# Vision tower with a mixture of experts: float32 products instead of products of high and low parts

**Profiler page.** The page is one execution under the profiler, slowest core; times in us unless marked ns, Lnnn a source line. Parts: engine busy times, 40 slices in busy tenths (PEclk is TensorE's granted clock), DMA queues, the critical chain, the costliest instruction groups (busy, mean ns, idle before and its releaser), DMA issues.

```text
span 561.7 us, 6268 instructions
## 1 busy us (share of the span) xinstructions
PE 412.9 (74%) x1925; PEld 308.9 (55%) x1925; DVE 456.7 (81%) x656; ACT 356.1 (63%) x411; POOL 138.5 (25%) x181
## 2 busy tenths in 40 slices
PE   2457776777687778687766655988549889999994
PEld 1335453555465556555443333988537566677653
DVE  5459996999799998999888784325699989999996
ACT  2289996999799979999398887002224634443431
POOL 8000000000000000050204320002663446676565
PEclk9869998999989998999888775999959989999999
DMA  7969465727574666637300000477000000000001
GB/s 246 230 178 240 111 195 156 200 77 195 147 198 127 173 170 177 192 158 142 49 1 1 1 0 1 76 121 105 4 0 1 2 19 20 15 5 20 20 19 40
DMA packets 78096, 53.76 MB, mean 96 GB/s; under 512 B 29254, under 2 KB 77078, under 8 KB 77846
## 3 DMA queue, kind: packets, MB, share of 16 engines
q1 hardware_dynamic: 77126, 52.92, 37.2%
q10 hardware_dynamic: 944, 0.53, 0.3%
HBM read 51.11 MB, written 5.47 MB: 101 GB/s over the span
## 4 chain that ended last, share of the span: by engine, by line
DVE 35%; ACT 18%; SPq 17%; PE 14%; issue 9%; DMA 5%; POOL 1%; DVEq 0%; POOLq 0%; ACTq 0%
SPq L247 15%; DVE ring_lo L1266 12%; ACT ring_hi L1141 8%; DVE arena L788 8%; PE ps L1551 5%; ACT arena L1187 5%; DMA arena<-in_x_dram 3%; ACT ring_hi L1130 3%; PE ps L954 2%; DVE arena L1352 2%; SPq L270 2%; DMA arena<-toeplitz_copies 2%; PE ps L956 1%; PE ps L955 1%; PE ps L1459 1%
## 5 line engine op out<-in xcount | busy, mean ns | idle before, releaser
L1266 DVE TENSOR_TENSOR ring_lo<-arena,ring_hi 84x2048 fp32r<-84x2048 f32 x56 | 214.2, 3861 | 30.3 <-ACT ring_hi L1141 16.3
L1141 ACT ACTIVATE ring_hi<-arena 84x2048 fp32r<-84x2048 f32 x42 | 161.0, 3897 | 19.0 <-DMA arena<-in_x_dram 11.7
L1459 PE MATMUL ps<-ring_lo,w_hi 128*128 128x512 f32 x224 | 68.1, 426 | 52.3 <-DVE ring_lo L1266 52.3
L1453 PE MATMUL ps<-ring_hi,w_hi 128*128 128x512 f32 x224 | 91.6, 409 | 18.5 <-ACT ring_hi L1130 12.4
L1453 PE MATMUL ps<-ring_hi,w_lo 128*128 128x512 f32 x224 | 90.7, 405 | 0.0
L1459 PEld LDWEIGHTS ps<-ring_lo,w_hi 128*128 128x128 f32 x224 | 38.3, 190 | 81.2 <-DVE ring_lo L1266 76.1
L788 DVE COPY_PREDICATED arena<-arena,ps 128x512 f32<-128x512 int32 x99 | 72.2, 734 | 7.5 <-ACT arena L618 0.7
L954 PE MATMUL ps<-w_hi,ring_hi 128*128 128x512 f32 x132 | 59.5, 451 | 7.5 <-DVE arena L788 7.5
L1065 POOL MEMSET arena<- 64x1024 f32 x8 | 7.3, 950 | 229.9 <-DVE ring_lo L1266 229.9
L1453 PEld LDWEIGHTS ps<-ring_hi,w_hi 128*128 128x128 f32 x224 | 44.2, 197 | 30.7 <-ACT ring_hi L1130 13.4
L1130 ACT ACTIVATE ring_hi<-arena 84x2048 fp32r<-84x2048 f32 x14 | 54.2, 3917 | 10.8 <-DMA arena<-in_x_dram 9.2
(11 more groups left out here) (172 smaller groups left out, 590.7 us busy)
## 6 DMA issues: line engine op xcount, KB each, us to landing
arena<-in_x_dram SPq DMA_DIRECT2D x192, 196.0 KB
arena<-toeplitz_copies SPq DMA_DIRECT2D x48, 128.0 KB, 3.9
toeplitz_copies<-toeplitz_rows SPq DMA_DIRECT2D x1, 3072.0 KB
out_dram<-h SPq DMA_DIRECT2D x14, 128.0 KB, 2.4
arena<-in_L_tok_W_dram SPq DMA_DIRECT2D x1, 1176.0 KB, 6.4
con<-in_constants_dram SPq DMA_DIRECT2D x1, 297.5 KB, 3.2
arena<-in_L_attn_W_proj_dram ACTq DMA_DIRECT2D x1, 256.0 KB, 6.6
arena<-in_L_attn_W_filt_dram ACTq DMA_DIRECT2D x1, 192.0 KB, 6.9
```

The lines of the kernel that those rows point to most:

```text
L1141: act.activation(hi_chunk[0:ROWS, r], x_chunk[0:ROWS, u, :, k * CK:(k + 1) * CK], ACT.Copy).then_inc(high_parts_ready, 1)
L1266: dve.tensor_tensor(lo_chunk[0:ROWS, r], x_chunk[0:ROWS, u, :, k * CK:(k + 1) * CK], hi_chunk[0:ROWS, r].bitcast(F32), ALU.subtract).then_ ...
L1453: ins = pe.matmul(ps[:, u, :], w[:, a:a + HID], ring_hi[:, r, j * GT:(j + 1) * GT], start=(k == 0 and j == 0 and w is w_hi), stop=False)
L1459: ins = pe.matmul(ps[:, u, :], w_hi[:, a:a + HID], ring_lo[:, r, j * GT:(j + 1) * GT], start=False, stop=(k == NCK - 1 and j == CK - 1))
```

**Timings so far.**

| | before |
|---|---|
| median of 3 runs | 562.87 us |
| the profiled execution: its own time, its span | 563.67 us, 561.7 us |
| busy: TensorE, VectorE, ScalarE, GpSimd | 412.9, 456.7, 356.1, 138.5 us |
| ScalarE's copies of pieces, 56, mean of one | 3.90 and 3.92 us |
| VectorE's subtractions of pieces, 56, mean of one | 3.86 us |
| ScalarE's first copy of a piece of groups 0, 2, 4, 6 | 30.15, 90.94, 150.23, 209.47 us |
| traffic into the arena while groups 2 to 4 are loaded | about 190 to 200 GB/s |
| last expert weight stored, at | 272.6 us |
| ScalarE's first move of a projection, first product of the convolution, at | 279.4, 347.4 us |
| ScalarE's stores of the rows of 512 tokens, from the second group of 512 on, begin at | 282.02, 291.14, 299.91, 309.07, 318.01, 327.14 us |
| 120 to 180 us: TensorE, VectorE, ScalarE busy | 45.9, 55.1, 54.2 of 60 us |
| 425 to 490 us: TensorE, VectorE, ScalarE busy | 57.3, 59.4, 32.0 of 65 us |

**Reference program.**

```python
h = tokens(x) @ W + b;  h = concat(class_token, h) * pos_embed
n = layernorm(h)
x4 = einsum('btw,wvs->btvs', n, W_proj)            # 128 -> 4 x 128
y = x4[..., 0]
for i in range(3):
    y = causal_convolution(y, filter[..., i]) * x4[..., i + 1]
h = h + y
n = layernorm(h)
logits = n @ switch_w.T + switch_b                 # 16 experts
route = argmax(softmax(logits));  p = max(softmax(logits))
place = how many tokens before this one took the same expert
out = where(place < capacity, n @ expert_w[route].T + expert_b[route], n) * p
return h + out
```

**Change tried.** High and low parts are gone. The ring of four slots holds whole pieces in float32; ScalarE copies the even pieces of a group, VectorE the odd ones, and each patch column has one float32 product. The load of a group waits until TensorE has used the last even piece of the group that had the slot. The weights are held once, the expert weights are stored by VectorE before the last two groups. Projections read the tokens themselves, so the rows, which overwrite the tokens, are stored after them: at the end of ScalarE's turn, and the statistics are read from PSUM. Logits and experts have one product each.

```diff
-        ring_hi = sb("ring_hi", [P, 2, CK * GT], F32R)
-        ring_lo = sb("ring_lo", [P, 2, CK * GT], F32R)
-        w_hi = sb("w_hi", [P, PATCH * HID + 4 * HID], F32R)
-        w_lo = sb("w_lo", [P, PATCH * HID + 4 * HID], F32R)
+        ring = sb("ring", [P, 4, CK * GT])
+        w_patch = sb("w_patch", [P, PATCH * HID])
+        w_rest = sb("w_rest", [P, 4 * HID + E * HID + E])
...
+        NS, NV = (NCK + 1) // 2, NCK // 2
+
+        def scalar_slot(k):
+            return k // 2 % 2
+
+        def vector_slot(u, k):
+            return 2 + (u * NV + k // 2) % 2
+
+        def columns(slot):
+
+            return ring[0:ROWS, slot].rearrange("p (j t) -> p t j", j=CK)
+
+        def moving(slot, j):
+            return ring[0:ROWS, slot, j * GT:(j + 1) * GT]
...
-                act.activation(ring_of(ring_hi, n, 0, NB), turned(n), ACT.Copy).then_inc(normed_high_ready, 1)
+                act.activation(ring_of(n, 0, NB), turned(n), ACT.Copy).then_inc(turned_tokens_stored, 1)
...
-            def low_parts(n):
-                dve.wait_ge(normed_high_ready, rank(n) + 1)
-                dve.tensor_tensor(ring_of(ring_lo, n, 0, NB), turned(n), ring_of(ring_hi, n, 0, NB).bitcast(F32),
-                                  ALU.subtract).then_inc(normed_low_ready, 1)
...
-                    x_h, x_l = (ring_of(q, n, k, k + 1) for q in (ring_hi, ring_lo))
-                    o = ps[:, lg_bank(n), k * E:(k + 1) * E]
-                    pe.matmul(o, x_h, w_hi[:, a:a + E], start=True, stop=False)
-                    pe.matmul(o, x_h, w_lo[:, a:a + E], start=False, stop=False)
-                    ins = pe.matmul(o, x_l, w_hi[:, a:a + E], start=False, stop=True)
+                    ins = pe.matmul(ps[:, lg_bank(n), k * E:(k + 1) * E], ring_of(n, k, k + 1), w_switch, start=True, stop=True)
...
-                    o, a = ps[:, g, :], g * EG * HID
-                    pe.matmul(o, x_h, w_hi[:, a:a + EG * HID], start=True, stop=False)
-                    pe.matmul(o, x_h, w_lo[:, a:a + EG * HID], start=False, stop=False)
-                    pe.matmul(o, x_l, w_hi[:, a:a + EG * HID], start=False, stop=True).then_inc(expert_groups_computed, 1)
+                    pe.matmul(ps[:, g, :], ring_of(n, k, k + 1), w_experts[:, g * EG * HID:(g + 1) * EG * HID], start=True, stop=True
+                              ).then_inc(expert_groups_computed, 1)
...
-                    sp.wait_ge(low_parts_ready, (i * 2 + u - 1) * NCK)
+                    sp.wait_ge(scalar_pieces_used, (i * 2 + u - 1) * NS)
                     load_images(sp, i * 2 + u, u)
...
-            for n in range(NG + 1):
-                src = tokens_of(n)
-                w = src.shape[1]
-                pool.wait_ge(token_high_ready, n + 1)
...
-                        next(work, None)
+            for _ in pool_carry(pool):
+                pass
...
             for u in range(2):
-                for k in range(NCK):
-                    n = u * NCK + k
-                    if k == 0:
-                        act.wait_ge(images_loaded[u], X_LOADED)
+                act.wait_ge(images_loaded[u], X_LOADED)
+                for k in range(0, NCK, 2):
+                    n = u * NS + k // 2
                     if n >= 2:
-                        act.wait_ge(high_parts_used, n - 1)
-                        act.wait_ge(low_parts_ready, n - 1)
-                    act.activation(hi_chunk[0:ROWS, n % 2], x_chunk[0:ROWS, u, :, k * CK:(k + 1) * CK], ACT.Copy
-                                   ).then_inc(high_parts_ready, 1)
+                        act.wait_ge(scalar_pieces_used, n - 1)
+                    act.activation(columns(scalar_slot(k)), x_chunk[0:ROWS, u, :, k * CK:(k + 1) * CK], ACT.Copy
+                                   ).then_inc(pieces_by_scalar, 1)
             with act.Fori(1, NG // 2) as i:
                 for u in range(2):
-                    for k in range(NCK):
-                        n0 = i * (2 * NCK) + (u * NCK + k)
-                        r = (u * NCK + k) % 2
-                        if k == 0:
...
-                act.activation(ring_hi[:, n % 2, 0:src.shape[1]], src, ACT.Copy).then_inc(token_high_ready, 1)
+                    act.wait_ge(images_loaded[u], i * X_LOADED + X_LOADED)
+                    for k in range(0, NCK, 2):
+                        act.wait_ge(scalar_pieces_used, i * (2 * NS) + (u * NS + k // 2 - 1))
+                        act.activation(columns(scalar_slot(k)), x_chunk[0:ROWS, u, :, k * CK:(k + 1) * CK], ACT.Copy
+                                       ).then_inc(pieces_by_scalar, 1)
+
 
             def by_row(n):
                 src = tokens_of(n)
-                act.wait_ge(tokens_turned, n + 1)
-                act.wait_ge(token_low_ready, n + 1)
+                act.wait_ge(variances_ready, n + 1)
+                act.wait_ge(projected, 1 + n * NB)
                 act.activation(src, ps[:, TR_BANKS[n % 2], 0:src.shape[1]], ACT.Copy).then_inc(tokens_stored_by_row, 1)
 
...
-            act.wait_ge(prepared_by_vector, V_CLS)
-            high(0)
-            act.wait_ge(tokens_ready, NG)
-            high(1)
-            by_row(0)
-            by_row(1)
             deviations(0)
             deviations(1)
-
-            high(2)
+            by_row(0)
             for n in range(1, NG + 1):
                 move(n, 0)
                 if n < NG:
-                    by_row(n + 1)
+                    deviations(n + 1)
                 move(n, 2)
-                if n + 2 <= NG:
-                    high(n + 2)
-                if n < NG:
-                    deviations(n + 1)
                 if not by_vector(n, 3):
                     move(n, 3)
-
+                by_row(n)
...
+            def piece(u, k):
+                dve.tensor_copy(columns(vector_slot(u, k)), x_chunk[0:ROWS, u, :, k * CK:(k + 1) * CK]
+                                ).then_inc(pieces_by_vector, 1)
+
+            def two_groups(i):
+                for u in range(2):
+                    dve.wait_ge(images_loaded[u], i * X_LOADED + X_LOADED)
+                    for k in range(1, NCK, 2):
+                        dve.wait_ge(vector_pieces_used, i * (2 * NV) + (u * NV + k // 2 - 1))
+                        piece(u, k)
+                        if k == 1:
+                            tokens(i * 2 + (u - 1), 1 - u)
+
             for u in range(2):
-                for k in range(NCK):
-                    n = u * NCK + k
-                    dve.wait_ge(high_parts_ready, n + 1)
+                dve.wait_ge(images_loaded[u], X_LOADED)
+                for k in range(1, NCK, 2):
+                    n = u * NV + k // 2
                     if n >= 2:
-                        dve.wait_ge(low_parts_used, n - 1)
-                    low(u, k)
+                        dve.wait_ge(vector_pieces_used, n - 1)
+                    piece(u, k)
                     if u and k == 1:
                         tokens(0, 0)
-            with dve.Fori(1, NG // 2) as i:
-                for u in range(2):
-                    for k in range(NCK):
-                        n = i * (2 * NCK) + (u * NCK + k)
...
-
+            with dve.Fori(1, NG // 2 - 1) as i:
+                two_groups(i)
             for k in range(5):
-                dve.wait_ge(expert_weights_high, k + 1)
-                a, w, bank = (k * GT, GT, EW_BANKS[k]) if k < 4 else (E * HID, E, EW_BANKS[3])
-                dve.tensor_tensor(w_lo[:, a:a + w], ps[:, bank, 0:w], w_hi[:, a:a + w].bitcast(F32), ALU.subtract
-                                  ).then_inc(expert_weights_low, 1)
...
-
+                dve.wait_ge(expert_weights_turned, k + 1)
+                if k < 4:
+                    dve.tensor_copy(w_experts[:, k * GT:(k + 1) * GT], ps[:, EW_BANKS[k], :]).then_inc(expert_weights_stored, 1)
+                else:
+                    dve.tensor_copy(w_switch, ps[:, FT_BANK, SW0:SW0 + E]).then_inc(expert_weights_stored, 1)
+            two_groups(NG // 2 - 1)
+            tokens(NG - 1, 1)
...
-                src = tokens_of(n)
+                src = ps[:, TR_BANKS[n % 2], 0:tokens_of(n).shape[1]]
                 nt = src.shape[1] // P
                 k0 = 0 if n else NB
-                dve.wait_ge(tokens_stored_by_row, n + 1)
+                dve.wait_ge(tokens_turned, n + 1)
...
+            def group(g, u):
+                for k in range(NCK):
+                    if k % 2:
+                        pe.wait_ge(pieces_by_vector, g * NV + (k // 2 + 1))
+                        slot, used = vector_slot(u, k), vector_pieces_used
+                    else:
+                        pe.wait_ge(pieces_by_scalar, g * NS + (k // 2 + 1))
+                        slot, used = scalar_slot(k), scalar_pieces_used
+                    for j in range(CK):
+                        a = (k * CK + j) * HID
+                        ins = pe.matmul(ps[:, u, :], w_patch[0:ROWS, a:a + HID], moving(slot, j),
```

(175 more changed lines are left out.)

15 lines of the change are left out of this document (removed).

**Estimate beforehand.** The prediction took loads waiting for TensorE to bound the patch stage, the late row store the projections, and TensorE the experts: 563 - 24 + 34 - 5 = 568 us, 80% range 548 to 586.

**Effect.** Slower: a run takes 27.7% more time than it did.

| | before | after |
|---|---|---|
| median, us | 563.48 (562.46 to 566.96, 4 runs) | 720.06 (718.16 to 723.26, 4 runs) |
| ratio | | 1.277, 95% interval 1.270 to 1.284 |
| profiled execution: its own time, its span | 563.67, 561.7 | 718.16, 715.9 |
| busy TensorE, VectorE, ScalarE, GpSimd | 412.9, 456.7, 356.1, 138.5 | 614.4, 276.2, 253.0, 115.6 |
| mean granted clock of TensorE | 0.919 | 0.701 |

The kernel became slower by 157 us, far outside the range of 548 to 586 us. The page of the kernel after, parts 1 and 2: busy time by engine, then 40 slices of the span.

The account below looks back on a forecast made before the run.

Parts of the forecast that it names:

- about 25 us for a group of 28: Patch stage: a plain float32 product takes 0.87 to 0.9 us, so TensorE needs about 25 us a group instead of 19.
- A patch stage that was to end 24 us earlier: Patch stage: copies no longer set the pace; two groups take 56 us instead of 59.3, stage ends about 24 us earlier.
- the other way that the forecast named: Patch stage loads at 241 GB/s instead of 195: gains 36 us, projections lose only 25, 547 us; faster was given 0.28.
- The projection stage: Rows stored last in ScalarE's turn delay TensorE: turns of 12.5 to 15 us instead of 8.5 to 9, about 34 us more.
- The chain in the trace is the forecast one: Projections: store, TensorE's transposes and products at low clock, ScalarE's move, then VectorE's move (2.6 us) and statistics (1.3 us).
- The expert stage: Experts: TensorE at 0.9 us a product becomes the pace, VectorE loses the subtraction; given as -5 us.
- the forecast had +5: Whole kernel: patch stage -24, projections +34, experts -5, from 563 to 568 us.

**Why the prediction was wrong.**

**The main cause, which the prediction did not have.** The change leaves out the zero rows with which the kernel had filled weights and pieces from 84 to 128 partitions. It looks like a saving; but products of 84 rows never raised TensorE's granted clock in this kernel. The clock stayed at 0.50, 1.2 GHz, from 36 to 320 us, although TensorE was busy for all of these 284 us, and a group of 28 products took 48 us instead of 24. With the zero rows put back alone the changed kernel took 576.05 us instead of 720.06. With the rows cut to 84 in the kernel before, and nothing else, that kernel took 612.18 us instead of 563.06, at a clock of 0.50 in most of the same stage. With 84 rows as in the change, but three products of 128 rows ahead of six of the groups, it took 668.7 us: where such a burst came right before the group, the group ran at 1.00 in 24 us. So 144 of the 157 us are the rows, and the float32 product is not to blame: on 128 rows the mean clock was 0.92 until the first move of a projection. Not shown is why 84 rows don't raise the clock, how many rows would, and whether the rows of the weights or of the pieces count: both were always changed together, and only 84 and 128 were run.

The Trainium skill, "TensorE: Matmul & The Clock Gate", Part 1, calls the low clock the default, released by activity; its table "Why this matters for your kernels" advises to keep TensorE continuously busy. The traces agree that idle time brings the low clock back: in the kernel after, TensorE was idle from 20 us on, and from 22 us the clock was 0.50. But 284 us busy out of 284 at 0.50 show that being busy is not enough with 84 rows. The same table, in its row on small-K matmuls, has one matmul of 32 rows take the time of one with 128. At equal clock this case agrees for 84 rows: 0.43 us a record for both at 1.00. What differs is the clock.

**The step that failed: "about 25 us for a group of 28".** The forecast let TensorE do the 28 products of a group in 25 us. The price of a product, 0.87 to 0.9 us, was worked out from the convolution's rows at clock 1.00, products of 128 rows, and put on products of 84 rows; and the sum allowed only about 1 us of low clock for two groups. Measured at full clock a product costs 0.87 us (24.3 us for 28), so the price was right at that clock. But six of the eight groups ran at 0.50 from their start to their end and one more after an idle time of 3.51 us, at 1.71 us a product and 48 us a group. A patch stage that was to end 24 us earlier ended 128 us later. The number of rows stood in the diff, as `[0:ROWS]` on the weights and the ring; the whole change also takes out the zeroing of the rings.

**The patch stage with the clock restored.** In the changed kernel with the zero rows put back the first move came at 265.1 us instead of 279.4, a gain of 14 us where 24 were forecast. The mechanism was the forecast one: copies no longer set the pace, and ScalarE waited for loads. Two groups were to cost 26 us for a load, 4 for a copy, 25 for the first group's products and 1 for the low clock, 56 instead of 59.3. Windows of that kernel (stretch, length, busy, clock, DMA share, GB/s):

```profile
84.00:88.00 4.00, 0.00 (x0) 0.00 (x0) 0.32 (x1) 0.34 (x1) 0.00 (x0) 0.99 0.64 188
...
92.00:96.00 4.00, 4.00 (x5) 1.79 (x6) 0.70 (x1) 3.44 (x1) 0.00 (x0) 0.50 0.73 201
96.00:100.00 4.00, 4.00 (x8) 1.64 (x7) 0.00 (x0) 1.24 (x1) 0.00 (x0) 0.73 0.70 201
...
122.00:144.00 22.00, 21.36 (x50) 9.12 (x48) 2.57 (x2) 8.54 (x3) 0.00 (x0) 1.00 0.69 194
```

TensorE was idle for 8.3, 7.6 and 5.5 us before groups 2, 4 and 6 and started each at 0.50. In group 2 the copy took 4.3 us (from 87.66). TensorE needed 27.6 us from its start at 91.94 until the next load was issued at 119.52, where the forecast had 25 + 1: the clock stayed at 0.50 to about 98 us, which costs about 3 us. The traffic began 1.8 us after the issue, near 121.3, which the forecast had left out, and the load was in at 146.77, 25.5 us later. That makes 59.1 us for two groups, hardly less than the 59.3 of the kernel before. When ScalarE began group 6 the gain was 4 us (205.34 us instead of 209.47); the other 10 came behind it, where the forecast had 14 of its 24. The loads ran at 194 GB/s, so the other way that the forecast named, loads at the 241 GB/s of the start once there is less copying, did not happen.

**The projection stage: right, a little too dear.** Storing the rows last in ScalarE's turn, with TensorE's transposes and projections behind it, was to cost 34 us; the stage took 93.6 us instead of 68.0, so 25.7. The chain in the trace is the forecast one: 2.97 us of waiting for the projection and 2.0 to 2.8 for the statistics, in turns of 11.1 to 14.6 us where the forecast had 12.5 to 15. The six turns took 12.8 us on average against 9.0 before, so 3.8 more each; 34 us over eight turns had been 4.25. The clock rose within TensorE's burst: 0.50 until 421 us in the turn shown, 1.00 from 422. That the place of the store is the cause is read from this chain; putting it back where it was has not been tried.

**The expert stage: near, with the wrong sign.** -5 us were forecast, without a working, and +3.1 measured. TensorE became the pace there, as forecast: it was busy for 39.92 of 40 us at clock 1.00 from 620 to 660 us of the kernel after, where it had been busy for 57.3 of 65 us before. With that, the subtraction that VectorE lost could bring nothing; no run tests this.

In sum, with the zero rows put back the stages make -14 + 26 - 2 + 3 = +13 us (patch, projections, convolution, experts); the forecast had +5. That kernel's 576 us lie inside the forecast range of 548 to 586, the changed kernel's 720 far outside it.

**What to carry to other kernels.**

A diff that makes matmuls read fewer partitions can cost the clock of a whole stage, as 128 to 84 did here. Look for zeroed padding rows before calling them waste, and check the clock line of the page for every stage whose shape changes, not only its busy share. A price per product may be carried from one stage to another only together with the clock it was measured at and the rows it used. And where a buffer is read and then overwritten in place, the overwriting store becomes part of the chain: look at where it stands in its engine's program.

**What the runs showed that was not expected.**

- 84 rows do not raise the clock, but hold it: 24.3 us at 1.00 after a burst of three products of 128 rows put ahead of a group, 46 us at 0.50 without a gap otherwise. With 84 rows the clock fell after idle times of 1.45, 1.71, 1.79, 3.51 and 3.92 us and held after 0.64; each of these is one event in one trace.
- The fall as such is not peculiar to 84 rows. In the kernel before, with 128, the clock stayed at 1.00 through an idle time of 1.42 us (at 135.10 us) and fell to 0.50 after one of 1.80 (at 217.26). But there it was back at 1.00 by 222 us, within 5 us of work, while with the bursts ahead of the groups, where it fell after 1.45 us, the 84-row products stayed at 0.50 for 44 us, until 128-row transposes came.
- Rows full of zeros count: padding with zeros to 128 rows was enough for a mean clock of 0.92 up to the first move.
- VectorE copies a piece (84 x 2048, float32, reordered) in 2.11 us, ScalarE in 3.79 (kernel after); the subtraction of two operands of that size had taken 3.86.
- Half the copying left the loads at 188 to 201 GB/s with 128 rows, where the kernel before had 192 to 201.
